# A graph network kernel: one-hots of the first pass made 8 to 13 tiles ahead instead of 4

**Profiler page.** How to read it: one execution, slowest core, us unless ns; L and a number is a source line. 1 busy time by engine, 2 the same in 40 slices (tenths; PEclk the granted TensorE clock), 3 DMA queues, 4 the chain that set the end, 5 groups by cost and what they waited for, 6 DMA issues and landing times. The chain is left out here.

```text
span 9001.3 us, 156131 instructions
## 1 busy us (share of the span) xinstructions
PE 7822.6 (87%) x44932; PEld 5771.7 (64%) x44932; DVE 4514.7 (50%) x12940; ACT 2120.4 (24%) x3391; POOL 6402.7 (71%) x6520
## 2 busy tenths in 40 slices
PE   3899889898967777777776999999999999999999
PEld 2444445555555455555545788888888888888888
DVE  7666454444422222222224566665666556666663
ACT  3222222333323222222222111111111112111112
POOL 3777777777756777777773677777777777777773
PEclk8899999999978888888886788988888889888888
DMA  4222333333335555555543222222222222222222
GB/s 159 77 88 86 108 91 120 118 117 117 116 97 163 133 135 134 135 134 134 135 121 96 65 58 58 58 58 58 58 58 58 58 58 58 58 58 58 58 58 86
DMA packets 655564, 830.52 MB, mean 92 GB/s; under 512 B 403024, under 2 KB 453921, under 8 KB 649425
## 3 DMA queue, kind: packets, MB, share of 16 engines
q0 software_dynamic: 202080, 414.26, 17.5%
q10 hardware_dynamic: 151834, 300.84, 10.5%
q1 hardware_dynamic: 301526, 114.06, 5.1%
HBM read 620.97 MB, written 207.61 MB: 92 GB/s over the span
## 5 line engine op out<-in xcount | busy, mean ns | idle before, releaser
L712 POOL DMA_INDIRECT arena<-up_tab,edge_i x3125 | 2948.8, 944 | 977.8 <-issue 932.5
L712 POOL DMA_INDIRECT rows<-h_tab,idx x1590 | 1741.8, 1095 | 634.0 <-issue 460.5
L712 POOL DMA_INDIRECT rows<-o_tab,idx x1590 | 1520.7, 956 | 489.8 <-issue 470.2
L1572 PEld LDWEIGHTS psum<-onehot,arena 128*128 128x128 f32 x12500 | 1646.6, 209 | 290.6 <-issue 100.2
L1572 PE MATMUL psum<-onehot,arena 128*128 128x64 f32 x12500 | 1612.7, 289 | 47.0 <-DVE arena L1618 46.7
L717 PE MATMUL psum<-hot,rows 128*128 128x64 f32 x6380 | 982.8, 310 | 727.4 <-DMA rows<-o_tab,idx 314.4
L717 PEld LDWEIGHTS psum<-hot,rows 128*128 128x128 f32 x6380 | 913.7, 223 | 840.4 <-issue 826.9
L1562 PE MATMUL psum<-M,work 128*128 128x256 f32 (+1 forms) x3750 | 1037.0, 422 | 0.0
L1562 PEld LDWEIGHTS psum<-M,work 128*128 128x128 f32 x3750 | 791.9, 226 | 298.1 <-issue 189.9
L1352 PE MATMUL psum<-arena 128*128 128x384 bf16 x4100 | 933.4, 387 | 7.9 <-DMA arena<-count_tab 7.9
L1049 PE MATMUL psum<-key_hot,row_hot 128*128 128x500 f16 (+2 forms) x3070 | 734.5, 359 | 107.6 <-DVE key_hot L987 75.4
(11 more groups left out here) (227 smaller groups left out, 8069.3 us busy)
## 6 DMA issues: line engine op xcount, KB each, us to landing
count_tab<-arena ACTq DMA_DIRECT2D x41, 3200.0 KB
arena<-count_tab ACTq DMA_DIRECT2D x410, 320.0 KB
arena<-up_tab,edge_i POOLq DMA_INDIRECT x3125
rows<-h_tab,idx POOLq DMA_INDIRECT x1590
rows<-o_tab,idx POOLq DMA_INDIRECT x1590
root_tab<-slot_c SPq DMA_DIRECT2D x50, 256.0 KB, 2.2
arena<-root_tab SPq DMA_DIRECT2D x50, 256.0 KB, 2.9
emb_tab<-turned ACTq DMA_DIRECT2D x125, 100.0 KB
```

The lines of the kernel that those rows point to most:

```text
L712: pool.indirect_dma_start(out=to[:, D * t:D * (t + 1)], out_offset=None, in_=tab, in_offset=bass.IndirectOffsetOnAxis(ap=nodes[:, t:t + 1] ...
L1572: last = nc.tensor.matmul(sums[:, W * half:W * (half + 1)], msgs[:, q % S, MP * t + D * half:MP * t + D * (half + 1)], onehot[:, q % S, t, ...
```

**Timings so far.**

- median of 3 runs: 8997.44 us (8995.82 to 8999.34)
- profiled execution: 9003.28 us
- span of its profile: 9001.3 us
- TensorE busy in the span: 7822.6 us (87%)
- GpSimd busy in the span: 6402.7 us (71%)
- VectorE busy in the span: 4514.7 us (50%)
- key one-hots are made from, to: 232.8 us, 2511.2 us
- stretch 1330 to 2515 us: TensorE, VectorE, GpSimd busy: 1065.40, 582.98, 847.60 us

**Computes.**

```python
def _sage_conv(h, src, dst, W_l, W_r, b, num_nodes):
    msg = h[src]
    agg = jax.ops.segment_sum(msg, dst, num_segments=num_nodes)
    deg = jax.ops.segment_sum(jnp.ones_like(dst, dtype=h.dtype), dst, num_segments=num_nodes)
    agg = agg / jnp.maximum(deg, 1.0)[:, None]
    return agg @ W_l + h @ W_r + b
...
h = jnp.maximum(_layernorm(x, axis=-1), 0.0)
x = x + _L0_gnn_ref(h, edge_index, ...)      # sage_conv, relu, sage_conv, + residual
h = jnp.maximum(_layernorm(x, axis=-1), 0.0)
x = x + _L1_gnn_ref(h, edge_attr_3, ...)     # messages with an edge MLP, segment_sum
```

**Modification.** The ring of key one-hots now holds 8000 columns instead of four tiles of the widest part, which is 13, 10, 8 and 8 tiles in the four parts. VectorE waits for a tile of the ring to be used only when it is that far ahead. `keep_block` of the block before moves from behind the first group to behind group `settled` (3, 3, 3 and 4), together with the making of `merge`, and TensorE's product that lists the block's degrees moves to the group after. Two small tiles of the late edges move into the arena to make room.

```diff
-KR = 4
+KEYS = 8000
...
+        def ahead_of(part):
+            return KEYS // (H * part.width)
+        def sparse_before(part, group):
+            return group * part.before // part.groups
+        def settled(part):
+            return min(part.groups - 3, -(-ahead_of(part) // part.tiles))
+        def key_of(key_hot, part, k):
+            n = H * part.width
+            return key_hot[:, k % ahead_of(part) * n:(k % ahead_of(part) + 1) * n]
...
-                key_hot, row_hot = tile("key_hot", [P, KR, most_keys], F16), tile("row_hot", [P, KR, P], F16)
+                most_ahead = max(ahead_of(p) for p in PARTS)
+                key_hot, row_hot = tile("key_hot", [P, KEYS], F16), tile("row_hot", [P, most_ahead, P], F16)
...
-                                    if k >= KR:
-                                        dve.wait_ge(tile_used, c + (k - KR + 1))
+                                    if k >= ahead:
+                                        dve.wait_ge(tile_used, c + (k - ahead + 1))
                                     elif begun(b) and k == 0:
                                         dve.wait_ge(tile_used, c)
...
-                                if gi == 0 and begun(b):
-                                    keep_block(b - 1, p - 1)
-                                if gi == 1:
+                                if gi == settled(part):
                                     if begun(b):
-                                        dve.wait_ge(merged, b)
-                                        dve.sem_inc(dve_waited, 1)
+                                        keep_block(b - 1, p + (sparse_before(part, gi) - 1))
                                     nc.vector.tensor_scalar(merge[:, :], iota_b[:, :], block_off[:, ds(b, 1)], None, ALU.is_equal).then_inc(merge_made, 1)
...
-                                if gi == 1 and begun(b):
+                                if gi == settled(part) + 1 and begun(b):
                                     pe.wait_ge(block_hots_made, b)
```

More of the change, by code:

```diff
@@ L741, in tile @@
                 return phase.enter_context(nc.sbuf_tensor(f"{name}_{names[name]}", shape, dt))
-            late_base, late_at = tile("late_base", [P, GROUPS]), tile("late_at", [1, GROUPS], I32)
+            late_base, late_at = arena[:, spare:spare + GROUPS], arena[0:1, spare + 700:spare + 700 + GROUPS].bitcast(I32)
             late_src, late_nodes = tile("late_src", [P, T], I32), tile("late_nodes", [P, T])
@@ L975, in body @@
                             dve.wait_ge(keys_in, b * 16 + 16)
+                            ahead = ahead_of(part)
                             def make(gi):
@@ L985, in make @@
                                         dve.sem_inc(dve_waited, 1)
-                                    nc.vector.tensor_scalar(row_hot[:, k % KR, :], iota_k[:, 0:P], keys[:, 1, k:k + 1], None, ALU.is_equal)
-                                    nc.vector.tensor_scalar(key_hot[:, k % KR, 0:H * part.width], iota_k[:, 0:H * part.width], keys[:, 0, k:k + 1],
+                                    nc.vector.tensor_scalar(row_hot[:, k % ahead, :], iota_k[:, 0:P], keys[:, 1, k:k + 1], None, ALU.is_equal)
+                                    nc.vector.tensor_scalar(key_of(key_hot, part, k), iota_k[:, 0:H * part.width], keys[:, 0, k:k + 1],
                                                             None, ALU.is_equal).then_inc(tile_made, 1)
-                                if gi == 0 and begun(b):
-                                    keep_block(b - 1, p - 1)
-                                if gi == 1:
+                                if gi == settled(part):
                                     if begun(b):
-                                        dve.wait_ge(merged, b)
-                                        dve.sem_inc(dve_waited, 1)
+                                        keep_block(b - 1, p + (sparse_before(part, gi) - 1))
                                     nc.vector.tensor_scalar(merge[:, :], iota_b[:, :], block_off[:, ds(b, 1)], None, ALU.is_equal).then_inc(merge_made, 1)
@@ L1048, in count @@
                                     for i in range(2):
-                                        last = nc.tensor.matmul(to[:, i, 0:half], row_hot[:, k % KR, :], key_hot[:, k % KR, half * i:half * (i + 1)],
+                                        last = nc.tensor.matmul(to[:, i, 0:half], row_hot[:, k % ahead_of(part), :], key_of(key_hot, part, k)[:, half * i:half * (i + 1)],
                                                                 start=(t == 0), stop=(t == part.tiles - 1))
                                     last.then_inc(tile_used, 1)
-                                if gi == 1 and begun(b):
+                                if gi == settled(part) + 1 and begun(b):
                                     pe.wait_ge(block_hots_made, b)
```

**Forecast.** TensorE was taken as the first pass's busiest engine, GpSimd's gathers close behind; 48 + 8 - 8, about 48 us saved, gave 8949 us, range 8925 to 8984 us.

**Outcome.** Run time stayed within half a per cent, up by 0.31%.

The changed kernel took 9025.40 us (median of six runs, 9010.44 to 9039.07) against 8998.39 us before (8992.92 to 9004.69): a ratio of 1.0031, with an interval of 1.002 to 1.0043. It is slower by 27 us, where 48 us less was forecast. The profiled execution, 9010.44 us, is the fastest of the six and only 7.2 us above that of the kernel before (9003.28 us). So the two traces show where time is lost, but not all of the 27 us.

The account below looks back on a forecast made before the run.

Parts of the forecast that it names:

- The key wait would go: At block edges in the last part, TensorE's wait for key one-hots goes: about 2.0 us per block, 48 us over 24 blocks.
- The closing steps may stand later without harm: At a block's start nothing needs the old block's closing steps early, and sparse groups come no later; no size given.
- The gathers have the room to follow: In the last part GpSimd waited 110.7 us for index loads, so its gathers can follow; 8 us given back.
- the sum: In the first pass: 48 us from the last part, plus 8 from parts one to three, less 8 for row waits.
- The other side: One-hots made in the apply stage slow concurrent gathers; TensorE waits for rows instead, near 9010 us; chance of slower 0.04.

**Why the prediction was wrong.**

The main cause of the loss is that GpSimd's gathers are held up while VectorE makes one-hots back to back and TensorE counts edges. The ring of 8 to 13 tiles gives VectorE longer unbroken runs (157 of at least 3 us instead of 116), the gathers of the first pass grew from 1741.8 to 1796.0 us, and TensorE now waits for gathered rows instead of keys. The proof is a pair of runs in which the row one-hots, every second operation of such a run, read PSUM: one gather in each took over 2.5 us (43 before the change and 66 after it without this edit), the gathers fell to about 1540 us in both kernels, and the same change then made the kernel 39.3 us faster (8977.62 to 8938.37 us) instead of 27 us slower (8998.39 to 9025.40 us). Where the change happened to shorten the gathers, with row one-hots by an operation with two SBUF inputs (2018.6 to 1969.6 us), it made the kernel faster too (9250.20 to 9218.10 us).

**The key wait would go: right.** The prediction took about 2.0 us a block from TensorE's wait for keys at the block's edge. The wait fell from 75.4 to 4.3 us in the pass, and TensorE's timeline runs from the merge products, which end a block, straight into the next block. What the removed wait was worth was sized too high, as the step that failed shows.

**The closing steps may stand later without harm: right as far as it was tried.** With `keep_block`, which closes a block, behind group 2 instead of the first and the ring cut back to 4 to 6 tiles the kernel took 8982.10 us, 0.23% faster than the kernel before beside it (9002.72 us).

**The gathers have the room to follow: the step that failed.** The prediction read 110.7 us of GpSimd's waiting for index loads as slack and gave back 8 us for waits on rows. The wait for rows rose by 96.8 us in the pass (167.4 to 264.2), twelve times that and more than the 71.1 us of key waits that went. Two things were wrong.

First, a gather's duration was held to be fixed while the other engines are rearranged. It could be seen in the trace of the kernel before that it is not: the median gather took 944 ns and the mean 1095 ns, so 1590 gathers held about 240 us (1590 x 0.151) over their usual length. Of these, 143 us lay in the 43 gathers over 2.5 us, the longest of 6.19 us, which ended with VectorE's runs of one-hots. The change added 54.2 us to the whole.

Second, GpSimd's idle time was not room. An index load waits for TensorE's sums of an earlier group, so GpSimd can wait for indices in the same stretch in which TensorE waits for rows. In the last part, the 24 blocks, the gathers took no longer in all (772.0 us before, 772.2 after), yet TensorE's wait for rows rose from 39.3 to 67.4 us, with 87.5 us of GpSimd's waits for index loads beside it. Without held gathers it is the same: with the row one-hots from PSUM the change took the last part's key wait from 55.1 to 7.1 us, and its wait for rows rose from 0.9 to 47.1 us. TensorE's wait for ScalarE's evictions, which the sum did not have, rose there too (16.8 to 33.9 us with the row one-hots from SBUF).

**Where the loss lies: not where the sum looked.** The prediction summed the last part and took the others at a third of their key waits as a gain. By the gathers' timeline, the last part gained 27.7 us (1093.9 to 1066.2) where 40 were forecast, and the second 6.0 us, while the first lost 20.2 us and the third 25.2 us. The gathers alone took 24.7, 16.8, 13.1 and 0.2 us longer in the four parts. With the row one-hots from PSUM the same change gained 5.7, 13.9 and 27.4 us in the first, second and last part and lost 9.1 us in the third. So it came out better by 25.9, 7.9 and 16.1 us in the first three parts and the same in the last, the one where the gathers had not grown. These are single traces of each kernel, and the 9.1 us of the third part stay unexplained. TensorE's granted clock was also lower in the two parts that lost: 0.91 before and 0.85 after in the first, 0.93 and 0.88 in the third. In the first, TensorE's busy time still fell (240.0 to 234.9 us), so the clock does not make that loss; in the third it rose by 7.9 us (488.1 to 496.0).

The stretch from 1330 us that stood for the 24 last blocks also held the end of the third part, since the last part's first one-hot is made at 1439.6 us; its key wait from there on was 50.4 us, so this slip alone moved little.

**The other side.** A way to a slower kernel was named: one-hots in the apply stage (the table products) slow the gathers that run at the same time, with 9010 us as its time and a chance of 4% for a slower kernel. One-hots did slow the gathers, but not there. In the stretches of table products VectorE made 182 key one-hots instead of 83, and the gathers there took 4.4 us in all over 944 ns each, against 2.8 us before. All 66 long gathers lay where TensorE counts edges, and so did the 43 before. The 151 ns between mean and median gather were the sign that should have raised the chance.

**How the hold works, as far as the runs show it.** A row one-hot by an operation with two SBUF inputs, put between the key one-hots, made things worse, not better: 9218.10 us, gathers of 1969.6 us. One that reads PSUM freed the gathers. The Trainium skill, page "SBUF — State Buffer", section "Who interferes with whom", says that VectorE and GpSimd share one pair of SBUF ports as an exclusive lock, that `tensor_scalar` can enter modes that take the pair, that an operation with two SBUF inputs contends with GpSimd's reads, and that one with at most one SBUF input outside those modes does not contend. On which operations hold a gather the traces agree: 85 gathers over 2.5 us with the two-input operation, 66 in the changed kernel, one with the operation on PSUM. That the operation on PSUM runs outside those modes is inferred; it took 337 ns against 252 ns. On how long a gather is held they differ: the section says that whoever issues first has the pair for one whole instruction, and here a gather stood through a run of many, up to 6.49 us.

**What stays open.** Not each gather that starts in such a run is held. In the changed kernel 265 gathers started in runs of at least 3 us while TensorE counted edges, with at least 1.5 us of the run to go, and 65 of them took over 2.5 us; of 56 that started so beside table products none did. Some key one-hots take longer instead (0.61 us against 0.47 us). What decides which of the two engines waits was not tried. The operation on PSUM also reads f32 where the one on SBUF reads f16, and the two were not tried apart. Why the ring of 8 to 13 tiles with `keep_block` at its old place is as slow as 9112.38 us was not found. And of the 27 us, the two traces show 12.3 us in the stretch of the gathers.

**What to carry to other kernels.**

Before an engine's work is bunched into longer unbroken runs, compare the mean with the median of GpSimd's indirect DMAs beside it. A mean well above the median (here 1095 and 944 ns) says that some of them already take longer; longer runs can then cost more of that, here 54.2 us. Idle time of GpSimd that waits on TensorE through an index load is not slack by itself: here it stood beside TensorE's own waits for rows. A ring that makes its producer pause may let another engine through: 4 to 6 tiles with the closing steps moved gave 8982.10 us and 49 long gathers, 8 to 13 tiles 9025.40 us and 66. Where a producer must run unbroken, let some of its operations read PSUM, which cost 85 ns more a piece here and brought the kernel with 8 to 13 tiles to 8938.37 us.

**What was not expected of the hardware.**

A gather of usually 0.94 us can be held for a whole run of VectorE's operations and not for one: up to 6.49 us in the changed kernel, and with the two-input operation 8.25 us in it and 8.55 us in the kernel before. Nearly all held gathers end at fixed distances from the end of the run, 0.1 or 1.3 us behind it in 64 of the 66 of the changed kernel. An operation of VectorE with two SBUF inputs is no opening for a gather: in place of the one-input row one-hot it cost the kernel before 2.8%.
